# Second layer's blocks: one PSUM bank per chain, one semaphore per step, and explicit orders of work

**Profiler page.** How to read it: one execution, slowest core, us unless ns; L and a number is a source line. 1 busy time by engine, 2 the same in 40 slices (tenths; PEclk the granted TensorE clock), 3 DMA queues, 4 the chain that set the end, 5 groups by cost and what they waited for, 6 DMA issues and landing times.

```text
span 476.1 us, 10009 instructions
## 1 busy us (share of the span) xinstructions
PE 386.1 (81%) x2633; PEld 276.5 (58%) x2634; DVE 268.5 (56%) x1050; ACT 242.8 (51%) x738; POOL 197.3 (41%) x264
## 2 busy tenths in 40 slices
PE   3799999999999926998698884667776788999930
PEld 3356566656666515998698871433535356777720
DVE  4756888788878872565433324445542625566624
ACT  1388788888878812655344543424433213444410
POOL 3521344355344362454334552054341512666640
PEclk9999999999999965999989996757986799999975
DMA  7302999886887013887476533210000111333217
GB/s 162 53 25 95 391 266 201 216 191 150 213 195 171 25 39 88 214 216 207 132 206 172 160 114 113 67 34 29 28 29 18 34 46 45 81 82 81 77 19 254
DMA packets 64671, 58.80 MB, mean 124 GB/s; under 512 B 6442, under 2 KB 53303, under 8 KB 64368
## 3 DMA queue, kind: packets, MB, share of 16 engines
q1 hardware_dynamic: 59888, 49.77, 41.8%
q0 software_dynamic: 4736, 8.47, 5.3%
HBM read 36.12 MB, written 23.39 MB: 125 GB/s over the span
## 4 chain that ended last, share of the span: by engine, by line
PE 69%; DVE 9%; issue 7%; DMA 6%; POOL 4%; ACT 2%; SPq 1%; DVEq 0%; POOLq 0%
PE bank L681 11%; PE bank L806 7%; PE bank L811 7%; PE bank L970 6%; PE bank L690 5%; PE bank L704 4%; PE bank L935 2%; DMA xt<-layer_rows 2%; PE bank L926 2%; PE bank L927 2%; POOL layer_rows L608 2%; PE bank L987 2%; PE bank L988 2%; PE bank L978 2%; PE bank L876 1%
## 5 line engine op out<-in xcount | busy, mean ns | idle before, releaser
L1015 ACT ACTIVATE ps<-bank,ntop 128x128 f32<-128x128 f32 x256 | 73.4, 378 | 13.1 <-DVE ntop L1232 13.1
L1082 ACT ACTIVATE hT<-bank,w 128x128 f32<-128x128 f32 x176 | 51.0, 368 | 56.7 <-PE bank L806 56.3
L681 PE MATMUL bank<-qexp 128*128 128x512 f32 x128 | 67.9, 613 | 3.2 <-POOL qexp L596 2.7
L661 POOL DMA_INDIRECT layer_outputs<-w_all x40 | 38.9, 971 | 39.4 <-DVE w_all L1595 20.9
L806 PE MATMUL bank<-xT,w 128*128 128x128 f32 x352 | 49.7, 287 | 5.1 <-issue 4.4
L649 POOL DMA_INDIRECT layer_rows<-rows_all,places x32 | 31.1, 973 | 53.7 <-DVE rows_all L1518 45.2
L690 PEld LDWEIGHTS bank<-ident,ps 128*128 128x128 f32 x256 | 31.9, 141 | 33.2 <-issue 29.5
L806 PEld LDWEIGHTS bank<-xT,w 128*128 128x128 f32 x352 | 45.2, 201 | 6.9 <-issue 6.7
L1024 ACT ACTIVATE pT<-bank 128x512 f32<-128x512 f32 x64 | 38.6, 603 | 19.8 <-PE bank L690 18.4
L811 PE MATMUL bank<-w_all,hT 128*128 128x128 f32 (+1 forms) x352 | 48.3, 282 | 0.5 <-issue 0.5
L1231 DVE TENSOR_REDUCE mx<-bank 128x4 f32<-128x512 f32 x64 | 43.8, 684 | 7.6 <-PE bank L681 6.0
(11 more groups left out here) (270 smaller groups left out, 776.5 us busy)
## 6 DMA issues: line engine op xcount, KB each, us to landing
w<-in_L_ffn_w_dram SPq DMA_DIRECT2D x44, 258.0 KB
layer_rows<-fill SPq DMA_DIRECT2D x10, 910.0 KB, 8.9
w_all<-in_L_ffn_w_dram SPq DMA_DIRECT2D x24, 256.0 KB, 4.6
qexp<-layer_outputs SPq DMA_DIRECT2D x8, 512.0 KB, 4.6
xt<-layer_rows SPq DMA_DIRECT2D x45, 65.0 KB
w_all<-layer_rows SPq DMA_DIRECT2D x40, 65.0 KB, 1.8
xfT<-in_xfT_dram SPq DMA_DIRECT2D x16, 128.0 KB, 2.8
layer_rows<-fill SPq DMA_DIRECT2D x25, 65.0 KB, 11.4
```

What stands on the lines that cost most here:

```text
L661: g.indirect_dma_start(ys1_dram, bass.IndirectOffsetOnAxis(ap=xt1[r][:, P:P + 1].bitcast(U32), axis=0), yb1[r][:, :], None, bounds_check=Y ...
L681: pe.matmul(psA[g % 2][:, :], qexp[b % 2][:, g, :], kexp[b % 2].rearrange("p g k -> p (g k)"), start=True, stop=True).then_inc(a_in_ps, 1)
L1015: m = s.activation(ps[g % 2][:, t, :], psA[g % 2][:, t * P:(t + 1) * P], ACT.Exp, bias=ntop[:, h:h + 1])
L1082: s.activation(hT[r % 2][:, c, :], banks[c][:, 0:P], ACT.Gelu, bias=w1[r][:, F0 + c:F0 + c + 1]).then_inc(gelu_done, 1)
```

**Timings so far.**

- time, median of 3: 479.05 us (478.87 to 483.51)
- profiled execution, its own time: 477.95 us
- span of its trace: 476.1 us
- PE busy: 386.1 us (81%)
- DVE busy: 268.5 us (56%)
- ACT busy: 242.8 us (51%)
- POOL busy: 197.3 us (41%)
- mean granted TensorE clock: 0.907
- first turned x2 on PE: 288.43 us
- first tile of the routed experts on PE: 393.16 us

**Task.**

```python
x = x + _L0_ffn_ref(_L0_cond_ref(x, ...), ...)                # first layer: 24 experts
# second layer, _L1_cond_ref
attn_in = jnp.tanh(jnp.einsum('bsd,da->bsa', hidden, W1) + b1)      # A = 32
scores = jnp.einsum('bsa,a->bs', attn_in, v)
masked_scores = jnp.where(mask, scores[:, None, :], NEG_INF)
p = jax.nn.softmax(masked_scores, axis=-1)
pooled = jnp.einsum('bjl,bld->bjd', p, hidden) / cnt[..., None]
# second layer, _L1_ffn_ref on pooled: 8 experts, top 2, and a shared one of width 352
scores = jax.nn.softmax(x @ gate_w.T, axis=-1)
topk_w, topk_i = jax.lax.top_k(scores, K)
...
return y + _swiglu_mlp(identity, sw_gate, sw_up, sw_down)
```

**Modification.** The blocks' two banks each (`pc`, `pd`) become one bank each, `ps_chain`, used for every step of a block's chain; the pooled rows and the shared down results use `ps_rows`; the shared expert's up matmuls get four banks of their own. The counting semaphores `f_*` and `b_*` become one semaphore per step. There are two buffers for x2T and four for plT instead of one and two. GpSimd adds both remaining residuals ahead of the rows. The loops over rounds are replaced by written orders on the three engines.

```diff
-        x2T = part(4)
+        x2T = [part(4), part(23)]
-        plT = [part(7 + i) for i in range(2)]
+        plT = [part(n) for n in (7, 8, 14, 15)]
...
+        ps_chain, ps_rows = banks[4:6], banks[6:8]
+        ps_gate, ps_up = (banks[0], banks[2]), (banks[1], banks[3])
...
             def send_rows(k):
-                pool.wait_ge(b_act, BACK_ACT * k + 3)
-                pool.wait_ge(b_dve, BACK_DVE * k + 5)
+                pool.wait_ge(ro_ready, k + 1)
+                pool.wait_ge(places_ready, k + 1)
+                pool.wait_ge(gates1_ready, k + 1)
...
+            add_residual(2)
+            add_residual(3)
             for k in range(NB):
-                if k + 2 < NB:
-                    add_residual(k + 2)
                 send_rows(k)
...
+            def turn_x2(k):
+                pe.wait_ge(x2_ready, k + 1)
+                if k >= 2:
+                    pe.wait_ge(places_ready, k - 1)
+                for t in range(BLK):
+                    m = pe.transpose(ps_chain[k % 2][:, t * P:(t + 1) * P], x2[:, BLK * k + t, :], ident[:, :])
+                m.then_inc(x2T_in_ps, 1)
...
             def shared(k, c):
                 n = NS1 * k + c
                 f, m = NSH[c]
-                up, down = (banks[2], banks[3]) if c != 1 else (pc[k % 2], pd[k % 2])
-                if c == 1:
-                    if k + 2 < NB:
-                        pe.wait_ge(f_dve, k + 3)
-                elif n > 0:
-                    pe.wait_ge(hsh_ready, n - 1 if c == 2 else n)
+                pe.wait_ge(plT_ready, k + 1)
+                if n >= 2:
+                    pe.wait_ge(hsh_ready, n - 1)
...
-            for n in range(NB + 2):
-                for stage in range(4):
-                    if n < NB and stage < 3:
-                        front(n, stage)
-                    if 0 <= n - 1 < NB:
-                        back(n - 1, stage)
-                if n >= 2:
-                    for c in range(NS1):
-                        shared(n - 2, c)
-                    shared_down(n - 2)
+            turn_x2(0)
+            hidden(0)
+            scores_along(0)
+            turn_x2(1)
+            turn_weights(0)
+            hidden(1)
+            pooled_turned(0)
+            scores_along(1)
+            logits(0)
+            pooled_rows(0)
+            shared(0, 0)
+            ranks(0)
+            shared(0, 1)
+            turn_weights(1)
+            turn_x2(2)
...
+            turn_weights(3)
+            pooled_turned(3)
+            shared_down(1)
+            logits(3)
+            pooled_rows(3)
+            shared(2, 1)
+            ranks(3)
+            shared(2, 2)
+            shared(3, 0)
+            shared_down(2)
+            shared(3, 1)
+            shared(3, 2)
+            shared_down(3)
...
+            silus(0, 0)
+            keep_pnT(1)
+            keep_x2T(2)
+            silus(0, 1)
+            keep_plT(1)
+            keep_rows(1)
+            tanhs(2)
+            route_exps(1)
+            silus(0, 2)
+            keep_x2T(3)
+            exps(2)
+            tanhs(3)
+            silus(1, 0)
+            silus(1, 1)
+            keep_pnT(2)
+            keep_plT(2)
+            exps(3)
+            keep_rows(2)
+            route_exps(2)
+            silus(1, 2)
...
             mixing(0)
             cb.join()
+            bend(0)
...
+            mixing(1)
+            weigh(0)
+            mixing(2)
+            bend(1)
+            choose(0)
+            weigh(1)
+            find_places(0)
+            route_gates(0)
+            mixing(3)
+            shared(0, 0)
+            shared(0, 1)
+            choose(1)
...
+            choose(3)
+            shared(2, 0)
+            find_places(3)
+            route_gates(3)
+            shared(2, 1)
+            shared(2, 2)
+            plan1()
+            shared(3, 0)
+            shared_sum(2)
+            shared(3, 1)
+            shared(3, 2)
+            shared_sum(3)
```

More of the change, by code:

```diff
@@ L325, in attention_moe_kernel @@
         x2_ready = sem("x2_ready")
[L326 to L331, removed]
+        x2T_in_ps = sem("x2T_in_ps")
+        x2T_ready = sem("x2T_ready")
+        th_in_ps = sem("th_in_ps")
+        th_done = sem("th_done")
+        bend_in_ps = sem("bend_in_ps")
+        bend_ready = sem("bend_ready")
+        pool_exp = sem("pool_exp")
+        pn_ready = sem("pn_ready")
+        pn_in_ps = sem("pn_in_ps")
+        pnT_ready = sem("pnT_ready")
+        pl_in_ps = sem("pl_in_ps")
+        plT_ready = sem("plT_ready")
+        ro_in_ps = sem("ro_in_ps")
+        ro_ready = sem("ro_ready")
+        lg1_in_ps = sem("lg1_in_ps")
+        ls_ready = sem("ls_ready")
+        e_done = sem("e_done")
+        picks1_ready = sem("picks1_ready")
+        rank1_in_ps = sem("rank1_in_ps")
+        places_ready = sem("places_ready")
+        gates1_ready = sem("gates1_ready")
         gu_in_ps = sem("gu_in_ps")
@@ L381, in attention_moe_kernel @@
         STEPS = B + 6
-        FRONT_PE, FRONT_ACT, BACK_PE, BACK_ACT, BACK_DVE = 3, 3, 5, 4, 5
         LOADS = 6
@@ L858, in _ @@
             down(E0 - 1 + nr * RING, RING - 1, w2_extra(round_word(pe, nr - 1), RING - 1))
[L861 to L915, removed]
@@ new lines, in turn_x2, with hidden @@
+            def turn_x2(k):
[5 more added lines that the diff above has]
+                m.then_inc(x2T_in_ps, 1)
+            def hidden(k):
+                pe.wait_ge(x2T_ready, k + 1)
+                pe.matmul(ps_chain[k % 2][0:A1, :], w1c, x2T[k % 2], start=True, stop=True).then_inc(th_in_ps, 1)
@@ new lines, in scores_along, with turn_weights, pooled_turned @@
+            def scores_along(k):
+                pe.wait_ge(th_done, k + 1)
+                pe.matmul(ps_chain[k % 2][:, :], vB, th[:, :], start=True, stop=True).then_inc(bend_in_ps, 1)
+            def turn_weights(k):
+                pe.wait_ge(pn_ready, k + 1)
+                for t in range(BLK):
+                    m = pe.transpose(ps_chain[k % 2][:, t * P:(t + 1) * P], pn[:, t, :], ident[:, :])
+                m.then_inc(pn_in_ps, 1)
+            def pooled_turned(k):
+                pe.wait_ge(pnT_ready, k + 1)
+                for t in range(BLK):
+                    m = pe.matmul(ps_chain[k % 2][:, t * P:(t + 1) * P], x2[:, BLK * k + t, :], pnT[:, t * P:(t + 1) * P], start=True, stop=True)
+                m.then_inc(pl_in_ps, 1)
@@ new lines, in pooled_rows, with logits @@
+            def pooled_rows(k):
+                if k >= 2:
+                    pe.wait_ge(shared_in, k - 1)
+                for t in range(BLK):
+                    m = pe.matmul(ps_rows[k % 2][:, t * P:(t + 1) * P], pnT[:, t * P:(t + 1) * P], x2[:, BLK * k + t, :], start=True, stop=True)
+                m.then_inc(ro_in_ps, 1)
+            def logits(k):
+                pe.wait_ge(plT_ready, k + 1)
+                for t in range(BLK):
+                    m = pe.matmul(ps_chain[k % 2][:, t * E1:(t + 1) * E1], plT[k][:, t * P:(t + 1) * P], gate1T, start=True, stop=True)
+                m.then_inc(lg1_in_ps, 1)
@@ new lines, in ranks @@
+            def ranks(k):
+                d = ps_chain[k % 2]
+                pe.wait_ge(picks1_ready, k + 1)
+                r0 = BLK * E1
+                pe.matmul(d[:, r0:r0 + E1], before[:, :], pickb[:, 0, :], start=True, stop=True)
+                pe.matmul(d[:, r0 + E1:2 * r0 + E1], onesb[:, :], pickb[:, 0, :].unsqueeze(1).broadcast_to([P, BLK, E1]), start=True, stop=False)
+                pe.matmul(d[:, r0 + E1:2 * r0], before[:, :], pickb[:, 1:, :].rearrange("p b e -> p (b e)"), start=False, stop=False)
+                for t in range(1, BLK):
+                    m = pe.matmul(d[:, r0 + (t + 1) * E1:2 * r0 + E1], onesb[:, :], pickb[:, t, :].unsqueeze(1).broadcast_to([P, BLK - t, E1]),
+                                  start=False, stop=(t == BLK - 1))
+                m.then_inc(rank1_in_ps, 1)
@@ L919, in shared @@
                 f, m = NSH[c]
-                up, down = (banks[2], banks[3]) if c != 1 else (pc[k % 2], pd[k % 2])
-                if c == 1:
-                    if k + 2 < NB:
-                        pe.wait_ge(f_dve, k + 3)
-                elif n > 0:
-                    pe.wait_ge(hsh_ready, n - 1 if c == 2 else n)
-                pe.matmul(up[0:m, :], wsg[:, f:f + m], plT[k % 2], start=True, stop=True)
-                pe.matmul(down[0:m, :], wsu[:, f:f + m], plT[k % 2], start=True, stop=True).then_inc(gu_in_ps, 1)
+                pe.wait_ge(plT_ready, k + 1)
+                if n >= 2:
+                    pe.wait_ge(hsh_ready, n - 1)
+                pe.matmul(ps_gate[n % 2][0:m, :], wsg[:, f:f + m], plT[k], start=True, stop=True)
+                pe.matmul(ps_up[n % 2][0:m, :], wsu[:, f:f + m], plT[k], start=True, stop=True).then_inc(gu_in_ps, 1)
             def shared_down(k):
-                acc = pr[k % 2]
+                acc = ps_rows[k % 2]
                 pe.wait_ge(hsh_ready, NS1 * (k + 1))
```

(202 more changed lines are left out.)

52 lines of the change are left out of this document (removed).

**After the run.** New time over old: 0.9373, so faster.

The changed kernel takes 450.03 us (median, 449.45 to 450.87) against 479.27 us before (478.87 to 483.51): ratio 0.9373, 95% interval 0.9318 to 0.9427. The profiled execution took 450.18 us, its span is 448.3 us.

The account below looks back on a forecast made before the run. No engine was taken as the bound; a lockstep of rounds, engines meeting several times in each, set the pace. 27 us (earlier last ranks) + 6 (shorter tail) - 6 (table loads, stalls) = 27 us gain: 452 us, range 445 to 461.

Parts of the forecast that it names:

- Last ranks 27 us sooner: Last block's rank matmuls: near 342 us instead of 369.39 us, 27 us earlier, as blocks 2 and 3 follow 0 and 1.
- the stagger to block 3: Between the chains up to the last ranks: 6 to 8 us of stagger and shared work, besides 25 us for the chain.
- 6 us less behind the last ranks: Last ranks to first tile: 23.8 us before, about 18 us after, with five shared matmul pairs and two down groups left.
- POOL's 10.2 us of scatters for the last block hide behind PE's tail: Behind the last ranks: POOL needs 8 x 1.27 = 10.2 us for the last block's rows, hidden, so no cost.
- Four more table loads cost 5.1 us: On ACT: Silu and Exp alternate more, so four more table loads cost 4 x 1.28 = 5.1 us.
- A stall or two, 1 us: In the fixed written orders: a stall or two, costing 1 us.
- the way to the other side that I feared: PE behind wrong waits, blocks 20 us apart as before, plus table loads: about 483 us; slower by over 1% 0.03.
- PE busy 68.0 us, DVE 45.9, ACT 36.8 over 290 to 390 us: Kernel before, where the change acts: these busy times, given as showing that nothing bounds the kernel for long.

**Why the prediction was right.**

I forecast 452 us (445 to 461) and faster; it is 450.03 us. The mechanism held in its main part, one of its steps missed, one cost was priced far too high, and part of the closeness is luck.

The main cause: the written orders of PE, ACT and DVE run the four blocks' chains over one another and put the shared expert's matmuls into the waits between their steps. With the new banks and semaphores kept and only the orders put back, the kernel took 479.62 us, ratio 0.9988 to before (0.9955 to 1.002), so nothing else in the change brings anything by itself. With the chains' order kept and the shared expert put behind them it took 473.29 us. So overlapping the chains by itself yields 6 to 8 us (ratio 0.9838 to before, 0.9798 to 0.9878), and the shared work in their gaps the other 21 to 23 us. It is nearly free there: 19.4 us of PE work lengthen the way to the last ranks by 1.3 us. PE's idle time on that way falls by 7.4 us, and at a mean granted clock of 0.88 instead of 0.64 the chains' own matmuls take an estimated 10.7 us less. Compared with the kernel before, the 312 matmuls of the whole stage (first turned x2 to first tile) fell from 74.0 to 61.6 us as the mean granted clock rose from 0.77 to 0.91, and PE's idle time from 31.0 to 12.4 us. My sum had no term for the clock.

Point by point:

- *Last ranks 27 us sooner, since blocks 2 and 3 follow in the same banks one pair later.* Right in kind: ranks of blocks 0 and 2 stand 25.95 us apart (I said 25), and the stagger to block 3 is 9.6 us (I said 6 to 8; it is 9.6 us with the shared expert behind the chains too). From the first turned x2 the way shrank from 80.96 to 55.81 us, 25.2 us.
- *6 us less behind the last ranks.* 23.8 us became 18.1 us, 5.7 us less, partly by luck. I counted five pairs of shared up matmuls behind the last ranks; there are four, so this was 1.7 us too much, and the wait for the rows, which I had put at nothing, added 1.0 us. PE's own tail would have reached the first tile after 17.1 us.
- *POOL's 10.2 us of scatters for the last block hide behind PE's tail.* This step failed. PE ended its shared work 16.3 us behind the last ranks; the first tile's rows were there after 18 us. I had counted only POOL's own 8 x 1.27 us and left out what stands before and after it. The chain of waits of the changed kernel, from the last ranks on (start us, duration us, what):

```profile
346.36 0.08 PE bank L928 x3
...
348.65 0.96 POOL layer_rows L667
349.61 0.30 issue
349.92 0.96 POOL layer_rows L667
...
357.59 0.96 POOL layer_rows L667
358.55 0.30 issue
358.85 2.27 DMA layer_rows<-rows_all,places
361.12 0.02 issue
361.14 0.03 SPq L526
...
362.28 1.84 DMA w_all<-layer_rows
364.12 0.14 issue
364.25 0.31 PE bank L1013
```

  The gates are ready by 348.5 us, 2.4 us after the ranks began. POOL is then still behind with the third block's rows (its last scatter is the one at 348.65), so the last block's eight start from 349.92 to 358.85 us, 1.4 and 8.9 us more. (Had POOL been free, they would have started 1.3 us sooner, which by my estimate is enough to hide them.) The last lands 2.3 us later, SyncE (SP), which issues the loads, needs 1.2 us to issue this one, the tile takes 1.8 us, and 0.1 us remain: 18.1 us. With half of the last block's scatters left out the first tile came 17.1 us after the last ranks, released by PE's own tail. The wait also cost clock: 1.82 us of idle in front of the first tile, then up matmuls of 1.36 and 1.54 us where 0.85 is normal, and 64.6 us instead of 63.25 us for the tiles. The miss is worth 1.0 us directly and 1.3 us by the clock, read from one trace of each kernel.
- *Four more table loads cost 5.1 us.* The four are there (742 ACT instructions against 738), at 1283 ns each, but with 8 of the 10 loads of the stage taken out (Tanh in place of Silu in the shared expert) the kernel took 450.06 us. With four of the last block's eight scatters left out as well, the first tile came 0.8 us sooner behind the last ranks than with the scatters alone left out. Three loads stood on the chain that ended last, and still the last ranks did not move: the chain passes from them to PE at two places where PE had waited only 0.25 and 0.84 us, and without the loads it still waited 0.25 and 0.69 us there. This term is the one that was mis-sized. The Trainium skill, "ScalarE: Activation LUTs", section "Table sets: the hidden batching unit", advises to batch activations by set; its section on the price ("What ACT_TABLE_LOAD costs") states about 1283 ns for the load and about 1380 ns of drain with it. The trace agrees with the 1283 ns; the drain it does not show, since the next activation starts 0.01 us after the load, so 1.28 us for a switch is what counts here. The change breaks the batching and gains by it: the order that PE needs was worth more than four loads that ACT has room for.
- *A stall or two, 1 us.* PE's waits between 296.5 and 347 us were 5.8 us, of which 4.2 us belong to the second block's x2 (3.9 us in the kernel before). The other four are 1.65 us, so the way to the other side that I feared, PE held up by the wrong waits until blocks are 20 us apart, did not come: ranks are 8.8, 17.1 and 9.6 us apart.
- Not forecast: 1.9 us more ahead of the stage. Nothing there was changed; other kernels with the same new orders start the stage between 288.29 and 290.43 us, before it was 288.43 us. It arises in the first layer's expert tiles, whose first matmuls start at 183.0 and 183.4 us and whose last at 285.1 and 287.0 us, before and after. As one kernel with the new orders starts at 288.29 us, I take it for scatter, which was not tested.
- *PE busy 68.0 us, DVE 45.9, ACT 36.8 over 290 to 390 us.* That row was summed over 280 to 380 us. Over 290 to 390 us they are 70.7, 44.3 and 35.7 us at a mean clock of 0.77; still nothing is full, and no term of the sum rests on it.

The sum was 27 + 6 - 6 = 27 us. What the runs put in its place is 25.2 + 5.7 us, less 1.9 and 1.3 us with 0.2 us back, 27.8 us of span. The 6 us that I took off for loads and stalls stand against 2.2 us of gain that did not come and 3.0 us of losses that I had not foreseen. They happen to be of one size, so the total is closer than its terms: that is luck.

**What to carry to other kernels.**

Where a long dependent chain leaves an engine idle in many short pieces, look for independent work of the same engine and write it into the pieces by hand; overlapping the chains without such a filler gave 6 to 8 us here, with it 29 us. Here the order was written on separate banks and one semaphore per step; measured without the order these are worth nothing, and whether it needs them was not tested. After such a change follow the side path (here GpSimd's scatters, their landing and the next load) from its last input to its last consumer, all hops included, before calling it hidden, and don't price a load or a stall by its length times its count on an engine that has room: 10 us of table loads were worth 0 to 0.8 us here.

**What the runs showed of the hardware.**

In these traces the clock of TensorE fell behind short waits at the start of the routed experts' tiles, and more was lost by it than the wait had grown: 1.0 us more wait went with 1.3 us, 1.8 us more with 3.4 us. Behind 0.83 us of idle the first tiles ran at 1.00; behind 1.82 us the clock of that 10 us was 0.84 and the tiles took 1.3 us more; behind 2.64 us it was 0.67 and they took 3.4 us more (63.25 us with the short wait in two kernels, 63.28 us in the kernel before, which has it too). So in that execution the kernel without table loads reached a fixed wait sooner and lost more clock behind it. Each of these is one trace, and the loss may vary from one execution to the next: that kernel's two executions of 452.2 us have a mean granted clock of 0.926 over the span, its four of 448.8 to 450.1 us 0.933 to 0.939. The Trainium skill, "TensorE: Matmul & The Clock Gate", section "HAM oscillation — how this bites in real kernels", describes a kernel in which waits for a DMA between bursts of matmuls bring the clock down and the next burst starts slow. The trace agrees in kind, with the 1.36 and 1.54 us matmuls behind the DMA wait.

The same effect seen over a stage: with the shared work taken out of the gaps, the clock stood at 0.50 over 330 to 340 us with PE 7.55 us busy in it, with the work in the gaps at 1.00 with 8.82 us busy. The filler thus kept the chain's own matmuls at 2.4 GHz in this stretch (eight logits matmuls 0.95 us instead of 1.87 us), and over the whole way to the last ranks this paid for about half of the filler's 19.4 us.
